# Experts' first product in three two-part float32r terms instead of one float32 product

## The chip, the cores and the metric

One core of one Trainium2 chip runs the whole program. The metric is device time in microseconds (us) of one execution; a kernel's time is the median of several. Engines are named as in the profile: PE is TensorE (PEld its weight loads, PEq or PEldq its sequencer, which works through the instruction stream), DVE is VectorE, ACT is ScalarE, POOL is GpSimd, SP only issues transfers.

## The reference, cut to what matters

```python
xn = layernorm(x)                                  # x: 4 x 1024 x 256, float32
x = x + attention(xn, W_qkv, b_qkv, W_out, b_out)  # 16 heads of 16, rotary embedding
      + ffn(xn)
# ffn: 16 experts, each token goes to 4 of them, and 2 shared experts
weights, idx = gate(xn, w_gate)                    # grouped top-4 of sigmoid scores
g = silu(einsum('th,efh->tef', xn, w1_e))          # h = 256, f = 128
u = einsum('th,efh->tef', xn, w3_e)
routed = einsum('tef,ehf,te->th', g * u, w2_e, combine)
shared = swiglu(xn, w1_s, w3_s, w2_s)
```

All inputs and the result are float32.

## The kernel before, in words

The program is written engine by engine, with semaphores between them, in four stages. Stage A normalises the tokens, projects them to queries, keys, values and routing scores, and stores them. Stage B is the attention: 16 groups of 4 heads, 16 steps each; for a step PE computes row maxima candidates (L1098) and scores (L1109) from tiles `kt` and `qt` of the type float32r, and multiplies the exponentials with the values (L1121, float32); DVE takes the maxima (L1048), ACT the exponentials (L1022). Beside it POOL plans the routing and sends every token's row four times, once for each of its experts, to `s_xg`, so that the rows of an expert lie together; each row carries its destination as a 257th number. SP loads all experts' weights `w13` (w1 and w3 side by side, 256 columns for an expert and each half of h) in one transfer during the first group (L898).

Stage C runs the routed experts over 144 tiles of 128 rows. For tile k: SP loads the rows into `xg` (L1174); PE transposes them into PSUM (`turn`, L1347, two instructions); ACT copies the result to `xt` (L1284); PE multiplies it with the expert's `w13` (`up`, L1354, two matmuls of 256 columns, of which the trace shows two records each); ACT computes the silu (L1290), DVE the gated product (L1308); PE transposes that (`turn_h`, L1362), DVE copies it to `ht` (L1303); PE multiplies with `w2` (`down`, L1367); DVE copies the result to `ys` (L1298); POOL turns the destination into an integer (`place`, L1268) and scatters the tile to `s_y` (`store`, L1274). Which expert a tile belongs to is known only at run time: PE's sequencer loads four numbers at a time from `eid` (`look_up`, L1338, a TENSOR_LOAD), and computes the address of the weights from them ahead of each matmul on `w13` or `w2` (`chosen`, L1341; in the trace one FUSED_REGOPS each).

Every engine walks through the tiles in a fixed order with lags, written by hand: in step n PE does turn(n), down(n-4), turn_h(n-3), up(n-1); DVE output(n-4), turned(n-3), gated(n-1) and at some steps a piece of the attention's normalisation (L1326); ACT turned(n), silu(n-1). The step is a loop body of eight on PE, ACT and POOL (`steps`), with a branch at its end (L123), and is written out on DVE and SP (`straight`). An instruction that waits holds up all that stand behind it on its engine. Stage D gathers each token's four results, adds the shared experts and the attention's projection, and stores.

Of the kernel before, what the change touches and what calls it, by code (L numbers as in the profile page):

```python
# [14 lines left out]
F32 = mybir.dt.float32  # L15
# [7 lines left out]
P = 128  # L23
# [7 lines left out]
NS = 2  # L31
# [106 lines left out]
def stage_a(nc, x, w_qkvg, b_qkv, rope, s_q, s_k, s_v, s_xn, s_xt, keep, first):  # L138

    W = 3 * C + E  # L140
    with ExitStack() as ctx:
# [40 lines left out]
        w_in, c_in, b_in, b3_in = sem("w_in"), sem("c_in"), sem("b_in"), sem("b3_in")  # L182
        id_ok, ones_ok, bp_ok = sem("id_ok"), sem("ones_ok"), sem("bp_ok")
# [10 lines left out]
        mats_ok = sem("mats_ok")  # L194
# [9 lines left out]
        def _(sp):  # L204
# [4 lines left out]
            for n in range(3):  # L209
                sp.dma_start(bias3[n:n + 1, :], bparts[n][:]).then_inc(b3_in, 16)  # L210
# [44 lines left out]
        def _(pool):  # L255
# [3 lines left out]
                                    pattern=[[-1, P]], channel_multiplier=1).then_inc(id_ok, 1)  # L259
            nc.gpsimd.memset(ones3[:], 1.0).then_inc(ones_ok, 1)  # L260
            nc.gpsimd.memset(vst[:], 1.0).then_inc(ones_ok, 1)

            nc.gpsimd.memset(keep["ones"][:], 1.0).then_inc(mats_ok, 1)
# [3 lines left out]
                                    pattern=[[1, P]], channel_multiplier=-1).then_inc(mats_ok, 1)  # L267
            pool.wait_ge(mats_ok, 2)
            for buf in range(2):
                for par in range(2):  # L270
                    rows = slice(par * LANE + LANE // 2, (par + 1) * LANE)
                    nc.gpsimd.memset(first["kt"][buf][rows, :, :].bitcast(F32), -1.0).then_inc(mats_ok, 1)
            pool.wait_ge(mats_ok, 6)
# [106 lines left out]
        def _(act):  # L380
# [4 lines left out]
            act.wait_ge(ones_ok, 2)  # L385
# [53 lines left out]
        def _(pe):  # L439
            pe.wait_ge(id_ok, 1)  # L440
            pe.wait_ge(ones_ok, 1)
            pe.wait_ge(w_in, 16)
            pe.wait_ge(b3_in, 48)
# [321 lines left out]
def stage_b(nc, s_q, s_k, s_v, s_m, s_o, s_xn, s_xg, w13, w2, w_out, b_out, keep, first):  # L765
# [5 lines left out]
    with ExitStack() as ctx:  # L771
# [27 lines left out]
        plan = {n: sb("p_" + n, sh, d) for n, sh, d in (  # L799
            ("ca", [P, NT, PAD + E], F32), ("cb", [P, NT, PAD + E], F32), ("rank", [P, NT, E], F32),  # L800
            ("ws", [P, NT], F32), ("rws", [P, NT], F32),
            ("itok", [P, NT * TOPK], I32), ("tok", [P, NT, TOPK], F32),
            ("s0", [P, NT, E], F32), ("s1", [P, NT, E], F32), ("itile", [P, 2], I32), ("ijt", [P, E], I32), ("jt", [P, E], F32), ("pad", [P, E], F32),
            ("d0", [P, E], F32), ("d1", [P, E], F32), ("inside", [P, E], F32), ("vacant", [P, E], U32),
            ("tile", [P, 2], F32), ("ifull", [P, NT], I32), ("full", [P, E, NT], F32), ("c0", [P, E], F32),
            ("c1", [P, E], F32), ("nt", [P, E], F32), ("off", [P, E], F32), ("pos", [P, NT, E], F32),
            ("prod", [P, NT, TOPK, E], F32),
            ("le", [P, 2, E], F32), ("eidf", [P, 2], F32), ("eidc", [P, 2], I32), ("filled", [P, NT], F32),
            ("slot", [P, 2, TOPK], U32), ("rows", [P, 2, TOPK, RW], F32))}
# [786 lines left out]
```

## Time and the profile before

| what | value |
|---|---|
| three runs, median (lowest to highest) | 1216.29 us (1216.06 to 1218.3) |
| span of the profiled execution | 1217.1 us |
| PE busy | 1150.2 us (95%) |
| DVE busy | 959.9 us (79%) |
| ACT busy | 750.6 us (62%) |
| POOL busy | 578.9 us (48%) |
| stage C, first to last product on `w13` | 848.5 to 1094.4 us |

### The profile page before, as it was taken

The page shows a single profiled execution, that of the slowest core. Times are in us where ns is not written, and L with a number is a line of the kernel's source. Part 1 is how long each engine was busy: PE and PEld are TensorE (multiplying, and loading weights), DVE is VectorE, ACT ScalarE, POOL GpSimd, SP SyncE. Part 2 cuts the span into 40 slices and gives each one's busy share as a digit, 9 for nine tenths or more (in the row PEclk, how much of TensorE's full clock was granted, in tenths as well). Part 3 has the DMA queues.
Part 4 walks back from the last instruction along what each step waited for, and adds up shares of the span by engine and source line. Part 5 has one row for each costly group of instructions (what it writes and reads, how often), then busy time and mean ns, then how long its engine had stood idle before and what let it go on. Part 6 is the DMA issues. An engine that isn't in the chain of part 4 may idle for free. (4 is left out here: it accounts for less than half of the span.)

```text
span 1217.1 us, 27786 instructions
## 1 busy us (share of the span) xinstructions
PE 1150.2 (95%) x8310; PEld 582.5 (48%) x8311; DVE 959.9 (79%) x1451; ACT 750.6 (62%) x1568; POOL 578.9 (48%) x861
## 2 busy tenths in 40 slices
PE   4999767999999999999999999998999999998998
PEld 2555422333333333333333333333788887875665
DVE  6575685999999999999999999970555555556888
ACT  3666303888888888888888888887333333330000
POOL 6999947354465653232322323231576666661000
PEclk9999955999999999999999999999999999999999
DMA  6466743454435453343324332402777666655765
GB/s 221 156 202 216 224 110 140 180 163 125 126 106 145 125 143 86 87 109 96 94 80 117 89 95 79 103 29 64 215 225 228 205 204 213 194 165 185 234 220 173
DMA packets 127288, 181.74 MB, mean 149 GB/s; under 512 B 41441, under 2 KB 88929, under 8 KB 125282
## 3 DMA queue, kind: packets, MB, share of 16 engines
q1 hardware_dynamic: 111842, 138.55, 39.6%
q0 software_dynamic: 15360, 42.04, 10.0%
q8 instruction: 55, 0.90, 0.3%
q14 instruction: 31, 0.25, 0.1%
HBM read 99.71 MB, written 80.81 MB: 148 GB/s over the span
## 5 line engine op out<-in xcount | busy, mean ns | idle before, releaser
L1048 DVE TENSOR_REDUCE mx<-pm 128x1 f32<-128x1024 f32 x512 | 620.6, 1222 | 31.4 <-PE pm L1098 30.6
L1022 ACT ACTIVATE pr<-pst 128x512 f32<-128x512 f32 x1024 | 556.6, 596 | 86.3 <-PE pst L1109 34.9
L1098 PE MATMUL pm<-kt,qt 48*128 48x512 f32 x1024 | 386.6, 461 | 13.4 <-DMA qt<-s_q 8.0
L1109 PE MATMUL pst<-qt,kt 50*128 50x512 f32 x1024 | 377.7, 449 | 6.5 <-DMA qt<-s_m 6.5
L1121 PE MATMUL po<-pr,vt 128*17 128x256 f32 x4096 | 322.9, 388 | 9.9 <-ACT osb L1032 9.6
L1098 PEld LDWEIGHTS pm<-kt,qt 48*128 48x128 f32 x1024 | 157.1, 192 | 237.5 <-DVE mx L1048 173.1
L1274 POOL DMA_INDIRECT s_y<-ys_c,slot_c x144 | 139.6, 969 | 85.7 <-issue 46.4
L1121 PEld LDWEIGHTS po<-pr,vt 128*17 128x17 f32 x4096 | 69.0, 95 | 198.9 <-issue 110.3
L1109 PEld LDWEIGHTS pst<-qt,kt 50*128 50x128 f32 x1024 | 152.8, 186 | 18.8 <-ACT pr L1022 10.9
L950 POOL DMA_INDIRECT s_xg<-p_rows,p_slot x128 | 125.2, 978 | 56.0 <-issue 29.8
L1354 PE MATMUL pd<-w13s,xt_c 128*128 x576 | 149.5, 382 | 0.4 <-ACT xt_c L1284 0.4
L1308 DVE TENSOR_TENSOR hb_c<-pd,sg_c 128x128 f32<-128x128 f32 x144 | 42.0, 292 | 121.0 <-ACT sg_c L1290 102.2
L1290 ACT ACTIVATE sg_c<-pd 128x128 f32<-128x128 f32 x144 | 40.0, 278 | 155.1 <-PE pd L1354 155.1
L928 POOL CAST mp<-mx 128x16 fp32r<-128x16 f32 x32 | 6.4, 199 | 264.1 <-DVE mx L1048 264.1
L1354 PEld LDWEIGHTS pd<-w13s,xt_c 128*128 128x128 f32 x576 | 99.1, 192 | 18.7 <-issue 0.6
L1367 PE MATMUL c_pY<-w2s,ht_c 128*128 x288 | 89.5, 393 | 4.1 <-DVE ht_c L1303 3.4
L1298 DVE COPY ys_c<-c_pY 128x256 f32<-128x256 f32 x144 | 60.7, 422 | 19.4 <-PE c_pY L1367 15.1
L1443 ACT ACTIVATE sg_d<-pd 128x512 f32<-128x512 f32 x16 | 9.6, 599 | 95.4 <-PE pd L1386 86.5
L457 PE MATMUL pQ<-wsb,xt_a 128*128 128x512 f32 x128 | 66.2, 641 | 0.0
L1473 DVE SCALAR_TENSOR_TENSOR spare<-yg,wk,spare 128x256 f32<-128x256 f32 x128 | 62.1, 485 | 4.6
L366 DVE TENSOR_TENSOR stg<-pR,stg 128x512 fp32r<-128x512 f32 x32 | 22.0, 691 | 47.6 <-ACT stg L432 45.9
L1284 ACT ACTIVATE xt_c<-pd 128x256 f32<-128x256 f32 x144 | 55.1, 383 | 5.6 <-PE pd L1347 4.7
(188 smaller groups left out, 1169.5 us busy)
## 6 DMA issues: line engine op xcount, KB each, us to landing
xg<-s_xg SPq DMA_DIRECT2D x144, 128.5 KB
yg<-s_y SPq DMA_DIRECT2D x32, 512.0 KB, 3.9
s_q<-stg SPq DMA_DIRECT2D x32, 256.0 KB
s_k<-stg SPq DMA_DIRECT2D x32, 256.0 KB
kt<-s_k SPq DMA_DIRECT2D x32, 256.0 KB
qt<-s_q SPq DMA_DIRECT2D x64, 128.0 KB
s_o<-osb SPq DMA_DIRECT2D x32, 256.0 KB, 6.9
w13s<-w SPq DMA_DIRECT2D x1, 4608.0 KB, 14.6
```

The source lines that it names most:

```text
L457: mm = pe.matmul(pQ[t % 2][:, :], xt[:, t, c, :], wsb[:, c, 0:2 * C], start=False, stop=(c == CC - 1))
L950: pool.indirect_dma_start(out=s_xg, out_offset=bass.IndirectOffsetOnAxis(ap=plan["slot"][:, sl, k:k + 1], axis=0), in_=plan["rows"][:, sl, ...
L1022: nc.scalar.activation(pr[:, (k % 2) * 4 + ORDER[i], :], pst[bank(gg, k, i)][:, :], ACT.Exp, scale=SCALE).then_inc(exp_ok, 1)
L1048: nc.vector.tensor_reduce(mx[:, half, col:col + 1], pm[slot][:, :, :].rearrange("p a n -> p (a n)"), AX.X, ALU.max).then_inc(mx_free, 1)
L1098: mm = pe.matmul(pm[slot][:, kk, :], qt[buf][rows, half, pair, qi * P:(qi + 1) * P], kt[buf][rows, pair, kk * 512:(kk + 1) * 512], start=T ...
L1109: pe.matmul(pst[bank(buf, k, i)][:, :], kt[buf][rows, pair, kc * P:(kc + 1) * P], qt[buf][rows, half, pair, :], start=True, stop=True)\
L1121: mm = pe.matmul(po[32 * h:32 * h + VW, cols], vt[buf][:, k % 8, h * VW:(h + 1) * VW], pr[:, (k % 2) * 4 + h, cols], start=(k % 8 == 0 and ...
L1274: pool.indirect_dma_start(out=s_y, out_offset=bass.IndirectOffsetOnAxis(ap=slot[:, t:t + 1], axis=0), in_=ys[:, t, :], in_offset=None).the ...
L1298: nc.vector.tensor_copy(ys[:, t, :], pY[t % 2][:, 0:C]).then_inc(ys_ok, 1)
L1354: mm = pe.matmul(pG[t % 2][:, 0:2 * F], xt[:, t % 2, c, :], w13[:, c, chosen(t), :].rearrange("p a n -> p (a n)"), start=(c == 0), stop=(c ...
L1367: pe.matmul(pY[t % 2][:, 0:C], ht[:, t % 2, :], w2[:, chosen(t), :].rearrange("p a n -> p (a n)"), start=True, stop=True).then_inc(yy_ok, 1)
L1473: ins = v.scalar_tensor_tensor(out=acc[:, k % 4, :], in0=yg[:, k % BUF_Y, n, :], scalar=keep["wk"][:, k, n:n + 1], in1=acc[:, k % 4, :], o ...
```

## The change

It replaces each float32 product of `up` by three float32r products. The weights are split into a high part `w13h` (rounded to float32r) and a low part `w13l` (the rest): during groups 6 to 13 of the attention SP loads an eighth of them each time into the idle `ys` (`raw_weights`), and POOL splits it with a CAST and a subtraction (`split_weights`). The single large load of the first group keeps only the shared experts. In stage C the rows are split too: ACT writes `xh` from PSUM, DVE writes `xl`, the rest (`low`), and `up` issues xh by w13h, xh by w13l and xl by w13h for each half of h. The copy of `down`'s result to `ys` moves from DVE to ACT (`output`). The destinations are stored as integers, and the copy to `slot` moves from POOL, where it stood first in a tile's work, to DVE behind `ht`, three steps later. Memory is shared anew (planning tiles, `yg`, `sg`, `hT` lie in `w13l`), a few semaphores are merged, and the loops of SP and POOL over the attention's groups are written out.

```diff
+            def raw_weights(n):
+                need(sp, keep["w13_ok"], 2 * n)
+                c, e = n // (RAWS // CC), n % (RAWS // CC) * CHUNK
+                sp.dma_start(keep["ys"][:, 0:RAW, :], w13[c * P:(c + 1) * P, e:e + CHUNK, :]).then_inc(raw_in, 16)
...
-                    sp.dma_start(keep["w13"][:], w13.rearrange("(c p) e n -> p c e n", p=P)).then_inc(w_in, 16)
+                    sp.dma_start(keep["w13"][:], w13[:, E:E + NS, :].rearrange("(c p) e n -> p c e n", p=P))\
+                        .then_inc(w_in, 16)
...
+            def split_weights(n):
+                size = CHUNK * 2 * F
+                wait_alone(pool, raw_in, 16 * (n + 1), passed)
...
+                nc.gpsimd.tensor_copy(high, raw).then_inc(keep["w13_ok"], 1)
+                wait_alone(pool, keep["w13_ok"], 2 * n + 1, passed)
+                nc.gpsimd.tensor_tensor(keep["w13l"][:, n * size:(n + 1) * size], raw, high.bitcast(F32), ALU.subtract)\
+                    .then_inc(keep["w13_ok"], 1)
...
-            def place(k, t, j):
-                wait_alone(pool, g_in[t], 16 * (j + 1), passed)
...
-                nc.gpsimd.tensor_copy(slot[:, t:t + 1], xg[:, t, C:RW]).then_inc(slot_ok, 1)
...
-            steps(pool, NX // PER, PER, NX, [(DOWN, store), (0, place)])
+            steps(pool, NX // PER, PER, NX, [(DOWN, store)])
...
-                nc.scalar.activation(xt[:, t % 2, :, :], pT[t % 2][:, 0:C].rearrange("p (c n) -> p c n", c=CC),
-                                     ACT.Copy).then_inc(xt_ok, 1)
+                nc.scalar.activation(xh[:, t % 2, :, :], pT[t % 2][:, 0:C].rearrange("p (c n) -> p c n", c=CC),
+                                     ACT.Copy).then_inc(xh_ok, 1)
+            def output(k, t, j):
+                act.wait_ge(yy_ok, k + 1)
+                need(act, y_out[t], j * 16)
+                nc.scalar.activation(ys[:, t, :], pY[t % 2][:, 0:C], ACT.Copy).then_inc(ys_ok, 1)
...
-            steps(act, NX // PER, PER, NX, [(0, turned), (UP, silu)])
+            steps(act, NX // PER, PER, NX, [(0, turned), (DOWN, output), (UP, silu)])
...
+            def low(k, t, j):
+                dve.wait_ge(xh_ok, k + 1)
+                nc.vector.tensor_tensor(xl[:, t % 2, :, :], pT[t % 2][:, 0:C].rearrange("p (c n) -> p c n", c=CC),
+                                        xh[:, t % 2, :, :].bitcast(F32), ALU.subtract).then_inc(xt_ok, 1)
...
                 nc.vector.tensor_copy(ht[:, t % 2, :], pH[t % 2][:, 0:P]).then_inc(ht_ok, 1)
+                need(dve, y_out[t], j * 16)
+                nc.vector.tensor_copy(slot[:, t:t + 1], xg[:, t, C:RW].bitcast(U32)).then_inc(slot_ok, 1)
...
-            straight(NX, PER, [(DOWN, output), (HT, turned), (UP, gated), (0, normalise)])
+            straight(NX, PER, [(0, low), (HT, turned), (UP, gated), (0, normalise)])
...
+            pe.wait_ge(keep["w13_ok"], 2 * RAWS)
...
-                for c in range(CC):
-                    mm = pe.matmul(pG[t % 2][:, 0:2 * F], xt[:, t % 2, c, :],
-                                   w13[:, c, chosen(t), :].rearrange("p a n -> p (a n)"),
-                                   start=(c == 0), stop=(c == CC - 1))
+                terms = [(c, a, w) for c in range(CC) for a, w in ((xh, w13h), (xh, w13l), (xl, w13h))]
+                for n, (c, a, w) in enumerate(terms):
+                    mm = pe.matmul(pG[t % 2][:, 0:2 * F], a[:, t % 2, c, :],
+                                   w[:, c, chosen(t), :].rearrange("p a n -> p (a n)"),
+                                   start=(n == 0), stop=(n == len(terms) - 1))
```

PE, the last step of stage C's loop body before the change (`pd<-ident,xg` is turn, `c_pY` down, `c_pH` turn_h, `pd<-w13s,xt_c` up; an ISA row is one computation of an address from the expert's number):

```order
L1347 MATMUL pd<-ident,xg 128x128 [waits c_xt_ok,g_in7]
L1347 MATMUL pd<-ident,xg 128x128
L1341 ISA [waits c_ys_ok,c_ht_ok]
L1367 MATMUL c_pY<-w2s,ht_c 128x256
L1362 MATMUL c_pH<-ident,hb_c 128x128 [waits c_ht_ok,c_hb_ok]
L1341 ISA [waits c_hb_ok,c_xt_ok]
L1354 MATMUL pd<-w13s,xt_c 128x256
L1341 ISA
L1354 MATMUL pd<-w13s,xt_c 128x256
```

PE, up in the same step after the change:

```order
L1370 ISA [waits c_hb_ok,c_xt_ok]
L1384 MATMUL pd<-w13h,xh_c 128x256
L1370 ISA
L1384 MATMUL pd<-w13l,xh_c 128x256
L1370 ISA
L1384 MATMUL pd<-w13h,xl_c 128x256
L1370 ISA
L1384 MATMUL pd<-w13h,xh_c 128x256
L1370 ISA
L1384 MATMUL pd<-w13l,xh_c 128x256
L1370 ISA
L1384 MATMUL pd<-w13h,xl_c 128x256
```

Two matmuls and two address computations of up have become six and six; the rest of the step stands as it did.

DVE, some steps of stage C before the change (`hb` is the gated product, one step has a piece of the normalisation, `ot`):

```order
L1308 TENSOR_TENSOR hb_c<-pd,sg_c 128x128 [waits c_hT_ok,c_sg_ok]
L1326 TENSOR_TENSOR ot<-ot,rb 128x512 [waits rb_in1,ot_in]
L1298 COPY ys_c<-c_pY 128x256 [waits yc_out3,c_yy_ok]
L1303 COPY ht_c<-c_pH 128x128 [waits c_yy_ok,c_hT_ok]
L1308 TENSOR_TENSOR hb_c<-pd,sg_c 128x128 [waits c_hT_ok,c_sg_ok]
L1298 COPY ys_c<-c_pY 128x256 [waits yc_out4,c_yy_ok]
L1303 COPY ht_c<-c_pH 128x128 [waits c_yy_ok,c_hT_ok]
```

DVE, steps at the same place after the change:

```order
L1336 TENSOR_TENSOR hb_c<-pd,sg_c 128x128 [waits c_hT_ok,c_sg_ok]
L1354 TENSOR_TENSOR ot<-ot,spare 128x512 [waits rb_in1,ot_in]
L1323 TENSOR_TENSOR xl_c<-pd,xh_c 128x256 [waits c_xh_ok]
L1329 COPY ht_c<-c_pH 128x128 [waits c_yy_ok,c_hT_ok]
L1331 COPY slot_c<-xg 128x1 [waits yc_out4]
L1336 TENSOR_TENSOR hb_c<-pd,sg_c 128x128 [waits c_hT_ok,c_sg_ok]
L1323 TENSOR_TENSOR xl_c<-pd,xh_c 128x256 [waits c_xh_ok]
```

The copy of `ys` is gone, `xl` stands first in a step, now behind a wait for ACT's `xh` instead of one for PE's down, and the one-column copy of `slot` stands between `ht` and `hb`.

## Rows read from the trace of the kernel before

**Rows 1.** The page: engine busy time, and PE's granted clock in 40 slices.

```profile
PE 1150.2 (95%) x8310; PEld 582.5 (48%) x8311; DVE 959.9 (79%) x1451; ACT 750.6 (62%) x1568; POOL 578.9 (48%) x861
...
PEclk9999955999999999999999999999999999999999
```

**Rows 2.** Windows over attention and stage C: busy us (instructions), clock, DMA share.

```profile
160.00:815.00 655.00, 633.84 (x5896) 226.92 (x5900) 624.03 (x550) 542.80 (x1009) 265.50 (x420) 0.96 0.40 111
848.00:1095.00 247.00, 243.91 (x1288) 197.41 (x1287) 140.43 (x447) 88.40 (x289) 163.05 (x280) 0.99 0.66 204
```

**Rows 3.** Source view of L1354: duration ns min/median/max, first and last start.

```profile
L1354 PE MATMUL pd<-w13s,xt_c x576: 379/379/790, 848.5 to 1094.4; 128*128 x192
```

**Rows 4.** Timeline of one tile's step in stage C: start, length, engine, instruction.

```profile
1014.62 0.38 PE L1347 MATMUL pd<-ident,xg 128*128 128x128 f32 x2
...
1014.73 0.30 PEld L1367 LDWEIGHTS c_pY<-w2s,ht_c 128*128 128x128 f32 x2
...
1014.84 0.60 PE L1367 MATMUL c_pY<-w2s,ht_c 128*128 x2
1015.05 0.38 ACT L1284 ACTIVATE xt_c<-pd 128x256 f32<-128x256 f32 x1
...
1015.28 0.27 PE L1362 MATMUL c_pH<-ident,hb_c 128*128 128x128 f32 x1
...
1015.38 1.03 PE L1354 MATMUL pd<-w13s,xt_c 128*128 x4
...
1015.82 0.28 DVE L1303 COPY ht_c<-c_pH 128x128 f32<-128x128 f32 x1
...
1016.25 0.27 PE L1347 MATMUL pd<-ident,xg 128*128 128x128 f32 x1
```

**Rows 5.** Source views of L1341, L61, L1351, window 1014.5 to 1015.2: PE's sequencer.

```profile
L1341 PEldq FUSED_REGOPS  x3: 53/53/68, 1014.5 to 1015.1; - x3
...
L61 PEldq EVENT_SEMAPHORE  x2: 51/51/51, 1014.7 to 1014.9; - x2
...
L1351 PEldq ALU_OP  x1: 32/32/32, 1014.8 to 1014.8; - x1
```

**Rows 6.** Source views of L123, L1338, and weight loads' timeline, at a loop end.

```profile
L123 PEldq ALU_OP  x1: 32/32/32, 1010.1 to 1010.1; - x1
L123 PEldq COMPARE_BRANCH  x1: 207/207/207, 1010.2 to 1010.2; - x1
L123 PEldq FUSED_REGOPS  x1: 53/53/53, 1010.4 to 1010.4; - x1
...
L1338 PEldq TENSOR_LOAD <-eid x1: 333/333/333, 1010.5 to 1010.5; - x1
...
1011.17 0.20 PEld L1347 LDWEIGHTS pd<-ident,xg 128*128 128x128 f32 x2 [0.34 <-issue]
```

**Rows 7.** Timeline of the attention, where PE works on float32r.

```profile
500.23 0.50 PE L1098 MATMUL pm<-kt,qt 48*128 48x512 f32 x1
...
500.34 0.19 PEld L1098 LDWEIGHTS pm<-kt,qt 48*128 48x128 f32 x1
...
500.57 0.40 PE L1098 MATMUL pm<-kt,qt 48*128 48x512 f32 x1
```

**Rows 8.** Groups of instructions: busy us, mean ns of one, idle before.

```profile
L1465 DVE TENSOR_TENSOR spare<-d_pA,spare 128x256 f32<-128x256 f32 x32 | 13.3, 420 | 8.3 <-PE d_pA L1502 8.3
...
L721 DVE TENSOR_TENSOR p_inside<-p_pad,p_tile 128x16 f32<-128x16 f32 x1 | 0.1, 113 | 0.0
...
L1274 POOL DMA_INDIRECT s_y<-ys_c,slot_c x144 | 139.6, 969 | 85.7 <-issue 46.4 <-DVE ys_c L1298 37.1 <-POOL slot_c L1268 1.3
```

**Rows 9.** Source views of L1326, L546 (DVE) and L630 (POOL): ns min/median/max.

```profile
L1326 DVE TENSOR_TENSOR ot<-ot,rb x16: 680/682/726, 924.3 to 1078.8; 128x512 f32<-128x512 f32 x16
...
L546 DVE COPY spare<-g_sc x4: 226/695/1310, 70.9 to 158.5; 128x128 f32 x3, 128x128 f32<-128x128 f32 x1
...
L630 POOL TENSOR_TENSOR p_prod<-p_prod x8: 409/942/2352, 262.1 to 825.2; 128x1024 f32<-128x1024 f32 x2, 128x512 f32<-128x512 f32 x2, 128x256 f32<-128x256 f32 x2, 128x128 f32<-128x128 f32 x2
```

More of the change, by code:

```diff
@@ L271, in _ @@
                     rows = slice(par * LANE + LANE // 2, (par + 1) * LANE)
-                    nc.gpsimd.memset(first["kt"][buf][rows, :, :].bitcast(F32), -1.0).then_inc(mats_ok, 1)
-            pool.wait_ge(mats_ok, 6)
+                    nc.gpsimd.memset(first["kt"][buf][rows, :, :].bitcast(F32), -1.0).then_inc(const_ok, 1)
+            pool.wait_ge(const_ok, 9)
             pool.wait_ge(c_in, 16)
@@ L882, in body @@
                     rows(2 * g + 1, 1, gg)
-                    if isinstance(g, int) and g < 2:
+                    if g < 2:
                         weights(g)
+                    if RAW0 <= g < RAW0 + RAWS:
+                        raw_weights(g - RAW0)
                     if not (isinstance(g, int) and g >= NG - 2):
@@ L906, in weights @@
                     .then_inc(w_in, 16)
-            rounds_last(sp, NG // 2, body)
+            for j in range(NG // 2):
+                body(j)
             for i in range(2):
@@ L997, in body @@
                             split(2 * g + 2 - half, half, place(g, SWITCH - 1 if half else SWITCH + 7, 1))
-                        if isinstance(j, int) and 4 * j + i < 5:
+                        if 4 * j + i < 5:
                             planning(4 * j + i)
+                        if not half and RAW0 <= g < RAW0 + RAWS:
+                            split_weights(g - RAW0)
                         if isinstance(j, int) and j == NG // 2 - 1 and i == 2:
@@ L1003, in body @@
                             send(*tile)
-            for j in range(3):
+            for j in range(NG // 2):
                 body(j)
-            with pool.Fori(3, NG // 2 - 1) as j:
-                body(j)
-            body(NG // 2 - 1)
             for i in range(2):
@@ L1169 @@
 FIRST_XG = 8
+RAW0, RAWS = 6, 8
+CHUNK = CC * E // RAWS
+RAW = CHUNK * 2 * F // C
 def load_slots(eng, s_xg, keep, k, t):
@@ L1385, in shared_up @@
         for c in range(CC):
-            mm = pe.matmul(keep["pd"][u % 2 * 2 + gu][:, :], w13[:, c, E + u % 2, gu * F:(gu + 1) * F],
+            mm = pe.matmul(keep["pd"][u % 2 * 2 + gu][:, :], w13[:, c, u % 2, gu * F:(gu + 1) * F],
                            keep["xT"][b][:, c, g % 2 * QH:(g % 2 + 1) * QH], start=(c == 0), stop=(c == CC - 1))
@@ L1546, in program @@
         stage_a(nc, x, w_qkvg, b_qkv, rope, s_q, s_k, s_v, s_xn, s_xt, keep, first)
-        keep.update(w13=sb("w13s", [P, CC, E + NS, 2 * F]), w2=sb("w2s", [P, E + NS, C]),
+        keep.update(w13h=sb("w13h", [P, CC, E, 2 * F], F32R), w13_ok=ctx.enter_context(nc.semaphore("w13_ok")), w2=sb("w2s", [P, E + NS, C]), w13=sb("w13s", [P, CC, NS, 2 * F]),
                     w_out=sb("wos", [P, CC, C]), b_out=sb("bos", [P, C]), osb=sb("osb", [P, 2, QH]),
-                    xg=sb("xg", [P, FIRST_XG, RW]), slot=sb("slot_c", [P, FIRST_XG], U32), ys=sb("ys_c", [P, 8, C]),
+                    xg=sb("xg", [P, FIRST_XG, RW]), w13l=sb("w13l", [P, CC * E * 2 * F], F32R),
+                    slot=sb("slot_c", [P, FIRST_XG], U32), ys=sb("ys_c", [P, 8, C]),
                     g_in=[ctx.enter_context(nc.semaphore(f"g_in{i}")) for i in range(FIRST_XG)],
```

81 lines of the change are left out of this document (42 added, 39 removed).

## Prediction

> **What bounds the kernel now.** I read the page first: PE is busy for 95% of the span and runs at the full clock in all but two of the 40 slices [rows 1]. The windows then split that by stage: in the attention DVE is busy for 624 of 655 us, in stage C PE for 243.9 of 247 us while DVE, ACT and POOL have room [rows 2]. So work taken from PE in stage C can shorten the kernel, and what is added to POOL or SP during the attention costs nothing as long as DVE's maxima go on. From its first to its last product on w13 stage C takes 245.9 us [rows 3].
>
> The timeline of one tile shows how. From one turn to the next it is 1016.25 - 1014.62 = 1.63 us, made of turn 0.22 (1014.62 to 1014.84), down 0.44 (to 1015.28), turn_h 0.10 (to 1015.38) and up 0.87 (to 1016.25, four records, 0.217 each) [rows 4]. 144 x 1.63 = 235 us; the other 11 us are steps that take longer, at the loop's end above all.
>
> The third thing to look at is not in the busy time: PE's sequencer. In one stretch three address computations, two semaphore instructions and one register instruction start within 0.6 us, at five distances of 0.12 us, though their own lengths are 0.03 to 0.07 [rows 5]. From the loop's first end instruction at 1010.1 to the weight load at 1011.17 nothing but sequencer work stands; the starts of its first four are 0.45 us apart for 0.29 of recorded length, 0.05 to 0.06 on top of each [rows 6]. So I charge a sequencer instruction its record plus 0.06 us. Before the change a normal step has three address computations (0.053, 0.053, 0.068) and about five others (0.03 to 0.05), 0.41 + 8 x 0.06 = 0.89, with the matmuls' own dispatch 0.9 to 0.96. A loop of eight adds the branch and two loads of 0.333, with what surrounds them about 1.5 us, 0.19 per tile. The sequencer thus needs 1.1 of 1.63 us, and PE loses time only at the loop's end (0.34 us idle, "issue") [rows 6].
>
> **The change, part by part.** *Up on the array.* What does a float32r matmul cost? In the attention the first one starts with its load at 500.23, streams from 500.34 (where the next load starts) and the second starts at 500.57: 0.23 us for 512 columns, half of that, 0.11 us, for 256 [rows 7]. The load of 128 columns takes 0.11 us as well (500.23 to 500.34), so it must hide completely. It can: down's first load starts at 1014.73 under turn's second matmul, and down's matmul starts at 1014.84 [rows 4]; a load of 0.11 behind a matmul of 0.11. Six terms are then 6 x 0.11 = 0.66 us against 0.87, and a step would fall from 1.63 to 1.42 us on the array.
>
> The Trainium skill's page "TensorE: Matmul & The Clock Gate", Part 3, The mechanism, says that a weight load overlaps with matmuls in flight only if it goes to other rows of the array. By that rule six terms would be 6 x 0.22 = 1.32 us and the step 2.08. The trace disagrees: both loads above use the same rows as the matmul that runs, and are hidden.
>
> *Up on the sequencer.* Each added matmul brings an address computation of its own, four more per tile. One costs 0.053 to 0.068 + 0.06 plus the matmul's dispatch, 0.11 to 0.145; I take 0.13, near the measured distance of 0.12. Four are 0.52 us (0.45 to 0.58). The sequencer's need per tile rises from 1.12 (1.09 to 1.15) to 1.64 (1.54 to 1.73) us, above the array's 1.42. It becomes the bound: 144 x 1.64 = 236 us. This is where the array's gain of 30 us goes.
>
> *DVE.* It loses the copy of ys and gains xl, which reads PSUM and SBUF for 128x256 elements: 0.42 [rows 8], against about the same for the old copy. The slot copy is not in the trace; nothing below 0, by the smallest DVE row 0.113 [rows 8], at most 0.28 (ht, 128 columns) [rows 4]; I take 0.12. Work per tile about 0.42 + 0.28 + 0.12 + 0.29 = 1.11, below 1.64. The order matters more: xl comes 0.43 (ACT's start after turn) + 0.38 + 0.03 = 0.84 us after turn's start [rows 4], ends at 1.26, and ht at 1.5. PE's sequencer wants ht 0.1 us after the next turn's start, at 1.64 + 0.1. It just fits, with 0.2 to spare. A step with a piece of the normalisation puts 0.68 us [rows 9] ahead of the next xl, which is then 0.5 late, and ht with it; behind it waits all of PE's stream. There are 16 such steps; half of them fall where the loads of expert numbers or the branch leave that time anyway, so 8 x 0.5 = 4 us.
>
> *ACT.* 0.38 for the output copy makes 1.04 us per tile; it finishes before the silu is wanted. Nothing.
>
> *POOL and SP in stage C.* POOL loses the place copy and keeps 0.97 us of scatter issue per tile [rows 8], nothing gained since it doesn't bound. Since slot is now copied three steps later, SP reloads an xg buffer some 4 steps ahead of its use, about 6.5 us, instead of 7. A stop of SP's queue for the reciprocals' round trip at tile 40 may show once: 0 to 3 us, I take 1.5.
>
> *The attention.* The splits cost POOL a cast and a subtraction of 1024 columns each, at most 2 x 2.35 us [rows 9], eight times; POOL is idle for 60% of that stage [rows 2], and its next duty there comes a quarter of a group, some 10 us, later. The loads are 0.5 MB each in place of one of 4.6 MB. Without that cover it would be up to 38 us; with it nothing. Merged semaphores and shared memory: nothing, all are waited for in the order in which they come. Stage D has the same instructions.
>
> *Sum.* Stage C: 236 + 4 + 1.5 = 241.5 instead of 245.9, 4 us less; the span 1217.1 becomes 1213, the median 1216.3 becomes **1212 us**. With the sequencer's bounds 144 x (1.54 to 1.73) + 5.5 = 227 to 255, that is 1197 to 1225; toward both ends it leans on every term being off the same way, so this case's own range is 1203 to 1222. The kernel gets slower once a step takes more than (245.9 - 5.5) / 144 = 1.67 us in the mean.
>
> **The rivals.** *The array stays the bound* (0.12): the sequencer is hidden, for instance because address computations overlap with dispatch. The step is 1.42 to 1.45, and stage C loses 144 x 0.2 = 29 us, gives back some 4 at the branches: 1190. For it speaks that PE is idle for 3 us only in stage C; against it that the idle time at the loop's end is exactly where the sequencer has most to do [rows 6].
>
> *The chain xh, xl, ht decides* (0.15): ht is late in every step, not only in the 16, since xl waits for ACT, whose silu stands ahead of xh. That takes some 0.1 us more per step than the sequencer alone, 144 x 0.1 = 14 us: 1226, slower. It decides if ht comes later than 1.74 us after turn's start; I find 1.5.
>
> *The slot copy waits for POOL* (0.06). A DVE copy between SBUF tiles took 0.226 us once and up to 1.31 in stage A, where POOL's operations ran beside it [rows 9]. Should it wait for the 0.97 us scatter issue in stage C, 0.3 us on average would fall on the chain in many steps: 144 x 0.15 = 22 us, 1234. Against it: DVE's normalisation, two SBUF inputs, took 680 to 726 ns in all 16 cases beside POOL's scatters [rows 9]. The Trainium skill, "SBUF — State Buffer", section "Who interferes with whom", gives the rule behind this: a DVE copy that uses both ports and a GpSimd instruction lock each other out. The slow copies agree with it; no row here shows it for a copy of one column.
>
> *The loads don't hide under float32r matmuls* (0.03): a step of 2.08, 144 x 0.45 = 65 us more, 1277. Against it stand the two hidden loads [rows 4, 7].
>
> *The sum of small things comes to nothing* is part of the likeliest case, since 2.4 us either way can't be told from no change (0.2%, 1213.9 to 1218.7).
>
> **How the numbers follow.** The likeliest case, the sequencer as the bound, has 0.62; its range of 1203 to 1222 puts 0.37 of that below 1213.9, 0.14 between and 0.11 above 1218.7. With the array's 0.12 on the fast side, 0.15 + 0.06 + 0.03 on the slow side, and 0.02 left over, added to no change along with 0.04 of the chain's case (if it costs only 0.03 per step): faster 0.49, same 0.2, slower 0.31. The range leaves out most of the array's case, and the two dearest ones: 1200 to 1228, which also holds the chain's.
>
> **What would show it.** In the changed kernel's trace: L1370's address computations, 1008 in place of 432, at distances of 0.12 to 0.14 us in up; L1384 with 864 matmuls of about 0.27 us whose starts lie 0.12 to 0.14 apart, not 0.11; steps of 1.42 to 1.5 us, longer by 0.5 and 1.1 where numbers are loaded; PE's idle time in stage C from 3 us to some tens, put down to "issue"; no change up to the attention's end. I am wrong if the matmuls of up stand 0.11 us apart and a step is 1.42 (array), if the sequencer's ISA for down waits for ht in most steps (chain), or if the slot copy's mean is above 0.3 us (port).

## The result and the profile after

The changed kernel takes 1225.79 us (median of 4 runs, 1223.46 to 1227.44) against 1217.26 us of the kernel before (4 runs, 1216.06 to 1218.3): the ratio is 1.0082, 95% interval 1.006 to 1.0104. It is slower by 8.5 us. I had forecast 1212 us, on the fast side, with 1226 inside the range but as the price of another mechanism.

The profiled execution took 1224.67 us with a span of 1221.9 us. The page of the kernel after, busy times and PE's granted clock, beside [rows 1]:

```profile
PE 1137.5 (93%) x8597; PEld 590.5 (48%) x8599; DVE 969.5 (79%) x1595; ACT 805.4 (66%) x1712; POOL 577.3 (47%) x733
...
PEclk9999956999999999999999999999999999999999
```

The windows over the attention and stage C (columns as in [rows 2]), and the source views of two of `up`'s three forms (the first form has its first matmul, the second its last) and of two DVE lines:

```profile
160.00:815.00 655.00, 634.47 (x5939) 227.49 (x5936) 624.52 (x551) 546.91 (x1017) 296.90 (x440) 0.97 0.40 111
848.00:1100.00 252.00, 230.63 (x1555) 202.99 (x1555) 148.70 (x588) 139.71 (x424) 135.55 (x140) 1.00 0.64 198
```

```profile
L1384 PE MATMUL pd<-w13h,xh_c x288: 277/363/574, 844.0 to 1099.2; 128*128 x144
L1384 PE MATMUL pd<-w13h,xl_c x288: 274/283/416, 844.6 to 1099.4; 128*128 x144
...
L1323 DVE TENSOR_TENSOR xl_c<-pd,xh_c x144: 359/424/426, 843.5 to 1097.2; 128x256 fp32r<-128x256 f32 x144
...
L1331 DVE COPY slot_c<-xg x144: 140/143/145, 848.7 to 1101.8; 128x1 uint32<-128x1 uint32 x144
```

PE has 13 us less work in the whole kernel and is idle more: in stage C it is busy for 230.6 of 252 us, where it was busy for 243.9 of 247. From the first to the last product of `up` stage C now takes 255.3 us (844.0 to 1099.4, rounded) instead of 245.9 [rows 3], 9.4 us more, which is the loss. (The profiled spans differ by 4.8 us only, because the attention ended 4.9 us earlier in this execution; the section on the reasons comes back to it.)

The timeline of PE in stage C shows one step that holds the loop's end, and behind it a normal one:

```profile
1011.82 0.37 PE L1384 MATMUL pd<-w13h,xh_c 128*128 x1
...
1012.51 0.30 PE L1384 MATMUL pd<-w13h,xl_c 128*128 x1
1013.57 0.43 PE L1376 MATMUL pd<-ident,xg 128*128 128x128 f32 x2 [0.76 <-issue]
...
1014.45 0.36 PE L1384 MATMUL pd<-w13h,xh_c 128*128 x1
...
1014.65 0.28 PE L1384 MATMUL pd<-w13l,xh_c 128*128 x1
...
1014.77 0.28 PE L1384 MATMUL pd<-w13h,xl_c 128*128 x1
...
1014.89 0.28 PE L1384 MATMUL pd<-w13h,xh_c 128*128 x1
...
1015.01 0.28 PE L1384 MATMUL pd<-w13l,xh_c 128*128 x1
...
1015.13 0.29 PE L1384 MATMUL pd<-w13h,xl_c 128*128 x1
...
1015.97 0.36 PE L1384 MATMUL pd<-w13h,xh_c 128*128 x1
```

The normal step is 1015.97 - 1014.45 = 1.52 us (median of all 1.54), the one with the branch 2.63 (median 2.62; a load of expert numbers stands in it too); the step that only loads expert numbers takes 2.06 (median). Before they were 1.63, 1.92 and 1.63. So the array's gain is there in the normal step, 0.09 us of the 0.21 that I had forecast for the array, and the two long steps of each eight give back 0.70 + 0.43 = 1.13 us (by the medians) against 6 x 0.09 = 0.54.

What the sequencer does in that normal step, from 1014.2 to 1015.8:

```profile
L1370 PEldq FUSED_REGOPS  x8: 53/58/68, 1014.2 to 1015.8; - x8
...
L61 PEldq EVENT_SEMAPHORE  x4: 51/51/51, 1015.1 to 1015.7; - x4
...
L1380 PEldq ALU_OP  x1: 32/32/32, 1015.6 to 1015.6; - x1
```

The eighth address computation belongs to the next step. The seven others, four semaphore instructions and one register instruction have about 0.65 us of records and fill the step: (1.54 - 0.65) / 12 = 0.074 us on top of each by the median step, with the dispatch of the matmuls between them in it. The first six of the computations by themselves, the same view up to 1015.0, stand (1014.9 - 1014.2) / 5 = 0.14 us apart, as do those of all tiles (median 0.137):

```profile
L1370 PEldq FUSED_REGOPS  x6: 53/58/68, 1014.2 to 1014.9; - x6
```

Of PE's own waits between 850 and 1080 us, "issue" stands ahead of everything else:

```profile
PE pd L1376 <- issue: 11.8, 22, 1.0
PE pd L1376 <- DVE xl_c L1323: 4.1, 9, 0.9
PE c_pY L1397 <- DVE ht_c L1329: 3.2, 10, 0.7
PE pd L1376 <- DMA xg<-s_xg: 1.0, 1, 1.0
```

These lines can't tell how often the sequencer itself waited for `ht`, since such a wait is called "issue" (see ys_on_dve). The times of single records can: an address computation of down that waited for `ht` starts 0.04 us after `ht` ends. That is so in 23 of the 144 tiles here, and the median distance is 0.14 us. In the kernel before it was so in 124 tiles, where it cost little: the array still had work, and PE waited for `ht` 8 times, 2.0 us in all.

### The profile page after: what moved, and what is told of

It is laid out like the page before. It is cut to its first block and busy times, and to the rows that moved or that the text cites. A ratio compares the mean times of both kernels' runs of the same rounds, so it can differ in the third digit from the quotient of the medians.

```text
span 1221.9 us, 28205 instructions
## 1 busy us (share of the span) xinstructions
PE 1137.5 (93%) x8597; PEld 590.5 (48%) x8599; DVE 969.5 (79%) x1595; ACT 805.4 (66%) x1712; POOL 577.3 (47%) x733
## 5 line engine op out<-in xcount | busy, mean ns | idle before, releaser
L1323 DVE TENSOR_TENSOR xl_c<-pd,xh_c 128x256 fp32r<-128x256 f32 x144 | 60.6, 421 | 62.4 <-ACT xh_c L1305 60.0
L1397 PE MATMUL c_pY<-w2s,ht_c 128*128 x288 | 93.7, 407 | 4.4 <-DVE ht_c L1329 4.2
L1384 PE MATMUL pd<-w13h,xh_c 128*128 x288 | 94.0, 326 | 0.8 <-DVE xl_c L1323 0.8
L1384 PE MATMUL pd<-w13h,xl_c 128*128 x288 | 84.4, 293 | 0.0
L1384 PE MATMUL pd<-w13l,xh_c 128*128 x288 | 83.0, 288 | 0.0
L1376 PE MATMUL pd<-ident,xg 128*128 128x128 f32 x288 | 56.5, 278 | 20.2 <-issue 12.0
L1305 ACT ACTIVATE xh_c<-pd 128x256 fp32r<-128x256 f32 x144 | 55.0, 383 | 26.5 <-PE pd L1376 26.2
L1311 ACT ACTIVATE ys_c<-c_pY 128x256 f32<-128x256 f32 x144 | 55.3, 384 | 23.1 <-PE c_pY L1397 16.8
L1475 ACT ACTIVATE w13l<-pd 128x512 f32<-128x512 f32 x16 | 9.6, 597 | 91.7 <-PE pd L1416 86.5
```

Of the source, the lines that this page charges most:

```text
L1311: nc.scalar.activation(ys[:, t, :], pY[t % 2][:, 0:C], ACT.Copy).then_inc(ys_ok, 1)
L1323: nc.vector.tensor_tensor(xl[:, t % 2, :, :], pT[t % 2][:, 0:C].rearrange("p (c n) -> p c n", c=CC), xh[:, t % 2, :, :].bitcast(F32), ALU. ...
L1376: mm = pe.transpose(pT[t % 2][:, c * P:(c + 1) * P], xg[:, t, c * P:(c + 1) * P], ident[:])
L1384: mm = pe.matmul(pG[t % 2][:, 0:2 * F], a[:, t % 2, c, :], w[:, c, chosen(t), :].rearrange("p a n -> p (a n)"), start=(n == 0), stop=(n == ...
L1397: pe.matmul(pY[t % 2][:, 0:C], ht[:, t % 2, :], w2[:, chosen(t), :].rearrange("p a n -> p (a n)"), start=True, stop=True).then_inc(yy_ok, 1)
```

## The experiments

Theory A: PE's sequencer bounds stage C, and what counts is how many instructions it has. Theory B: the chain xh, xl, ht on ACT and DVE. Theory C: the array. Theory D, added later: a matmul whose address stands in a register is slow itself. Stage C is taken from the source view of `up`, first to last matmul; it has none of the run-to-run differences of the attention in it, but each figure is of one execution. Steps are medians over the eighteen groups of eight tiles, from one tile's first matmul of `up` to the next tile's. Ratios are to the kernel before, on the same chip; every interval leaves out 1, though most differences are below 2%.

| kernel | stage C, us | normal / load / branch step, us | median, us | ratio (95%) |
|---|---|---|---|---|
| before | 245.9 | 1.63 / 1.63 / 1.92 | 1215.0 to 1217.3 | |
| after | 255.3 | 1.54 / 2.06 / 2.62 | 1225.8 | 1.0082 (1.006 to 1.0104) |
| one_address | 236.1 | 1.48 / 1.49 / 1.90 | 1206.1 | 0.9926 (0.9904 to 0.9947) |
| share | 238.9 | 1.48 / 1.62 / 2.24 | 1212.6 | 0.9967 (0.9945 to 0.999) |
| share_straight | 232.0 | 1.48 / 1.89 / no branch | 1204.9 | 0.992 (0.9901 to 0.994) |
| before_plus8 | 320.8 | 2.03 / 2.63 / 3.12 | 1294.0 | 1.0652 (1.0623 to 1.0681) |
| after_straight | 241.3 | 1.48 / 1.94 / no branch | 1213.9 | 0.9976 (0.9958 to 0.9994) |
| share_straight4 | 232.7 | 1.48 / 1.51 / no branch | 1205.1 | 0.9899 (0.9865 to 0.9933) |
| small_pieces | 235.5 | 1.48 / 1.54 / no branch | 1209.2 | 0.9949 (0.993 to 0.9968) |
| before_plus4 | 264.3 | 1.63 to 1.72 / 1.93 / 2.51 | 1233.2 | 1.015 (1.0119 to 1.0182) |
| ys_on_dve | 269.2 | 1.58 to 1.76 / 2.08 / 2.60 | 1240.4 | 1.0204 (1.0176 to 1.0232) |
| before_straight | 242.1 | 1.63 / 1.63 / no branch | 1210.3 | 0.9961 (0.9947 to 0.9976) |
| small_pieces_later | 230.1 | 1.48 to 1.53 / 1.55 / no branch | 1201.8 | 0.9882 (0.9855 to 0.9909) |

### Fewer address computations: one_address and share

```diff
-                for n, (c, a, w) in enumerate(terms):
+                e = chosen(t)
+                for n, (c, a, w) in enumerate(terms):
...
-                                   w[:, c, chosen(t), :].rearrange("p a n -> p (a n)"),
+                                   w[:, c, e, :].rearrange("p a n -> p (a n)"),
```

This is share: up has four register instructions instead of six address computations, and two of the four are short ones, with a record of 0.03 us. one_address has `w13h[:, 0, e, :]` in the last line and one computation.

> The changed kernel with one address computation per tile for up's six matmuls instead of six: all six read the same 256 columns of w13h of the chosen expert, so the sum is not the expert's product, while the array's work (six loads, six matmuls of 256 columns) stays. Theory A (PE's sequencer bounds stage C): five computations fewer, 5 x 0.14 = 0.70 us per tile; the sequencer's 1.54 us of a normal step falls to 0.84, below the array's 1.42, only the step with the branch stays longer at 1.9; per eight 7 x 1.42 + 1.9 = 11.9 us, stage C 214 us plus some 6 for the normalisation = 220 instead of 255, the kernel near 1190. Theory B (the chain xh, xl, ht on ACT and DVE decides): nothing of it is changed, 1226 as the changed kernel. Theory C (the array: float32r matmuls and loads cost more than 0.11 us each): likewise 1226.

> The changed kernel with the chosen expert's value taken once per tile in up, so that the two matmuls that read the same part of w13h share an address: four computations per tile instead of six, two of them a single register instruction. Theory A (sequencer): 2 x 0.14 + 2 x 0.02 = 0.32 us less per tile; a normal step falls to the array's 1.42, the step with the register load to 1.75, that with the branch to 2.3: per eight 6 x 1.42 + 1.75 + 2.3 = 12.6 us, stage C 227 plus some 6 = 233 instead of 255, the kernel 1202 to 1206, faster than both kernels. Theory B (chain) and C (array): 1226, unchanged.

Source view of `up` in one_address, and in share:

```profile
L1385 PE MATMUL pd<-w13h,xh_c x576: 276/281/576, 845.3 to 1081.3; 128*128 x192
```

```profile
L1385 PE MATMUL pd<-w13h,xh_c x288: 277/363/561, 851.1 to 1089.7; 128*128 x144
```

Both shorten stage C, by 19 and 16 us, with the array's and the other engines' work untouched. B and C would have had it unchanged and fall as the bound of the changed kernel. But both gave less than I wrote for A (236.1 us for 220, 238.9 for 233): the normal step stops at 1.48 us, not at 1.42, and steps behind a piece of the normalisation stay at 1.96 or more. The kernel before has such steps at the same 16 tiles (1.96 to 2.08 us), so they are no cost of the change.

### PE's part written out: share_straight, after_straight, share_straight4, before_straight

```diff
-            steps(pe, NX // PER, PER, NX, [(0, look_up), (0, turn), (DOWN, down), (HT, turn_h), (UP, up)])
+            straight(NX, PER, [(0, look_up), (0, turn), (DOWN, down), (HT, turn_h), (UP, up)])
```

share_straight also has LOOK = 8; its load of eight numbers overwrites those that down and up of the tiles before still need, so these tiles are multiplied with another expert's weights.

> As the kernel with shared addresses, with PE's part of stage C written out straight instead of in a loop of eight steps, and the expert numbers loaded eight at a time instead of four: no branch, no computed semaphore thresholds, one register load per eight tiles. Theory A (sequencer): the two long steps of each eight go, every step is the array's 1.42 to 1.45, stage C 144 x 1.43 + 6 = 212 us instead of 255, the kernel near 1183; should the straight code have to be fetched more slowly than it is used, it shows as idle time of PE. Theory B and C: 1226 less at most the branch's 18 x 0.5 = 9 us, 1217.

> The changed kernel with PE's part of stage C written out straight instead of in a loop of eight; all six address computations per tile stay. Theory A (sequencer's count of instructions): the twelve register instructions per eight tiles that compute semaphore thresholds go (12 x 0.1 / 8 = 0.15 us per tile) and so does the branch (1.1 us per eight): a normal step needs 1.54 - 0.15 = 1.39 us, below the 1.48 that the array showed in the runs so far, the step with the register load 1.9; per eight 6 x 1.48 + 2 x 1.75, stage C 223 to 228 plus 6 to 8 for the normalisation = 229 to 236, the kernel 1200 to 1208. Theory D (a matmul with a register's address is itself slower, so that it is the six of them and not the number of all instructions): a normal step stays at 1.54, only the branch goes: 144 x 1.54 + 18 x 0.5 + 7 = 238, the kernel 1208 to 1211.

> The changed kernel with shared addresses and PE's part straight, expert numbers loaded four at a time as in both kernels. Theory A: every normal step at the array's 1.48, the step after a register load 1.6, steps behind a piece of the normalisation 1.96: 144 x 1.48 + 36 x 0.12 + 16 x 0.48 + some 6 for the first and last steps = 231 to 234 us, the kernel 1204 to 1208. Theory D: the same.

> The kernel before with PE's part of stage C written out straight instead of in a loop of eight. Theory A: the sequencer had 0.5 us to spare per normal step there, so only the step with the branch gets shorter, from 1.92 to 1.63 us: 18 x 0.29 = 5 us less, 1210 to 1213, where the changed kernel lost 14 us of stage C by the same edit. If the loop itself cost something in every step, it would be as much here, 14 us less: 1202.

The timeline of PE in share_straight4, one step:

```profile
1014.34 0.37 PE L1385 MATMUL pd<-w13h,xh_c 128*128 x1
1014.55 0.28 PE L1385 MATMUL pd<-w13l,xh_c 128*128 x1
1014.67 0.28 PE L1385 MATMUL pd<-w13h,xl_c 128*128 x1
1014.78 0.28 PE L1385 MATMUL pd<-w13h,xh_c 128*128 x1
1014.90 0.28 PE L1385 MATMUL pd<-w13l,xh_c 128*128 x1
1015.01 0.28 PE L1385 MATMUL pd<-w13h,xl_c 128*128 x1
1015.13 0.38 PE L1376 MATMUL pd<-ident,xg 128*128 128x128 f32 x2
1015.35 0.60 PE L1398 MATMUL c_pY<-w2s,ht_c 128*128 x2
1015.79 0.27 PE L1393 MATMUL c_pH<-ident,hb_c 128*128 128x128 f32 x1
1015.82 0.36 PE L1385 MATMUL pd<-w13h,xh_c 128*128 x1
```

Nothing is idle in it: 0.79 us for up, 0.22 for turn, 0.44 for down, 0.03 until up follows turn_h. This is the array's own step, 1.48 us. (Two of each eight steps stay longer, at 1.60 and 1.69 us; why is open.)

share_straight came out at 232.0 us for 212 expected (1204.9 us for 1183). Its normal step is the array's too, but 0.06 us above the 1.42 of that sum, its load of eight numbers makes one step in eight 1.89 us long, and one step of 4.06 us is SP's stop, of which more below.

after_straight keeps all six computations, and its normal step falls to the same 1.48 us once the threshold computations are gone: so D falls, and it is the number of the sequencer's instructions. The steps with a register load stay long, though, 1.94 us: by my estimate of 1.39 us a sequencer could make good 0.09 us in a step of 1.48, not the 0.5 us of a load, and the trace leaves it even less: medians of 1.46 to 1.57 us from up's first address computation to the next tile's in the normal steps between two loads. I had overlooked that, hence 241.3 instead of 229 to 236 (1213.9 us for 1200 to 1208). With two computations fewer in share_straight4 the steps with a load take 1.51 and 1.55 us, and the one behind every second load 1.69. The same edit is worth 14.0 us to the changed kernel and 3.8 us to the kernel before, as A says. No cost of fetching the straight code shows: the normal steps are 1.48 us in the three changed kernels and 1.63 in before_straight.

### More register instructions in the kernel before: before_plus8, before_plus4

```diff
+            extra = pe.alloc_register("extra")
+            pe.reg_mov(extra, 0)
+
+            def more(t):
+                for _ in range(4):
+                    pe.reg_mul(extra, extra, expert[t])
+                pe.reg_alu(extra, extra, expert[t], ALU.bitwise_and)
```

`more(t)` stands behind each of turn's two transposes and ahead of and behind turn_h's; before_plus4 lacks the last line. The register stays 0 and is added to an address at the end of the stage.

> The kernel before with eight more register instructions per tile on PE's sequencer (four fused groups of four multiplications and four single ones, on a register that is read only at the end), nothing else changed. Theory A (a register instruction costs its record plus 0.055 to 0.06 us, and the sequencer has 0.5 us to spare per tile): +0.82 to 0.95 us of need per tile, 1.93 to 2.06 us against the array's 1.63, stage C 278 to 297 us instead of 246, the kernel 1249 to 1268. Theory B and C (the sequencer's work is hidden behind the array or overlaps with it): 1217, unchanged.

> The kernel before with four more fused groups of register instructions per tile (two of them take up a threshold computation, so that it is 25 more instructions per eight tiles), nothing else changed. Theory A: the kernel with eight more showed normal steps of 2.03 us; without its four single instructions that is 2.03 - 4 x 0.1 = 1.63, just the array's own step, but the two long steps of each eight are then bare: 1.63 + 0.5 and 1.63 + 1.1 us. Per eight 8 x 1.63 + 1.6 = 14.6, stage C 263 us instead of 246, the kernel 1230 to 1237. Theory B and C (array or chain): they fell with the first four runs; by them 1217.

Source views of `up` in before_plus8 and in before_plus4:

```profile
L1362 PE MATMUL pd<-w13s,xt_c x576: 379/379/635, 846.8 to 1167.6; 128*128 x192
```

```profile
L1361 PE MATMUL pd<-w13s,xt_c x576: 379/379/790, 842.7 to 1107.0; 128*128 x192
```

With not one matmul, copy or transfer more, the kernel before gets 75 us of stage C longer, and 18 us with the smaller dose. So the sequencer's instructions decide as soon as its 0.5 us to spare per step are used up. In before_plus8 the down computations that wait for `ht` fall from 124 to 8 tiles: `ht` is ready long before the sequencer asks for it. The normal step of before_plus8 is 2.03 us, as expected; the sum was too low (320.8 us for 278 to 297) since I had not added the two long steps (+0.6 and +1.1 us per eight) in full. With them, before_plus4 came out at 264.3 for 263 expected.

### The chain on DVE: ys_on_dve

```diff
             def output(k, t, j):
-                act.wait_ge(yy_ok, k + 1)
-                need(act, y_out[t], j * 16)
-                nc.scalar.activation(ys[:, t, :], pY[t % 2][:, 0:C], ACT.Copy).then_inc(ys_ok, 1)
+                dve.wait_ge(yy_ok, k + 1)
+                need(dve, y_out[t], j * 16)
+                nc.vector.tensor_copy(ys[:, t, :], pY[t % 2][:, 0:C]).then_inc(ys_ok, 1)
...
-            straight(NX, PER, [(0, low), (HT, turned), (UP, gated), (0, normalise)])
+            straight(NX, PER, [(0, low), (DOWN, output), (HT, turned), (UP, gated), (0, normalise)])
```

> The changed kernel with the copy of ys back on DVE, behind xl and ahead of ht in DVE's order, instead of on ACT. DVE's work per tile rises from 1.14 to 1.55 us, and ht comes some 0.4 us later behind turn_h. Theory A (sequencer): the normal step of 1.54 us leaves next to nothing beside 1.55 us of DVE work, so between no change and +0.05 us per step, 1226 to 1233; PE's address computation for down should now wait for ht in many steps. Theory B (the chain xl, ht already set the step in the changed kernel): its 0.4 us is added to every step, 144 x 0.4 = 58 us, 1280.

The waits of PE's weight loads between 870 and 1090 us, in ys_on_dve:

```profile
PEld pd L1376 <- issue: 17.4, 26, 1.0
PEld c_pY L1397 <- issue: 14.7, 59, 0.6
PEld pd L1376 <- DVE xl_c L1323: 2.8, 3, 0.9
```

and in the kernel after:

```profile
PEld pd L1376 <- issue: 18.6, 27, 1.2
PEld c_pY L1397 <- issue: 4.5, 11, 0.6
PEld pd L1376 <- DVE xl_c L1323: 4.0, 4, 1.1
```

Neither expectation holds: 13.9 us, between A's 7 and B's 58. Now down's weights come late 59 times instead of 11, though "issue" and not DVE is named: it is the sequencer that waits for ht, ahead of its address computation. By the records that is so in 100 of 144 tiles instead of 23, and a sequencer with no time to spare passes each delay on to the next tile. So the bound of the changed kernel is the sequencer, but the chain lies only some 0.1 us behind it (0.14 - 0.04), and moving the copy of ys to ACT was worth 14 us. That 0.42 us more on DVE cost 0.1 us per step and not 0.3 fits with the order of the program, in which the `ht` that a turn's step delays is wanted one step later, so that the chain spans two steps: (0.42 - 2 x 0.1) / 2 = 0.11. This is argued; no run tests it.

### The steps of 1.96 us: small_pieces, small_pieces_later

On top of share_straight4:

```diff
-                if late or not 0 <= n < PIECES:
+                if late > 3 or not 0 <= n < PIECES:
                     return
                 c, m = n % CC, n // CC
-                cols = slice(m * QH, (m + 1) * QH)
+                cols = slice(m * QH + late * P, m * QH + (late + 1) * P)
...
-                nc.vector.tensor_tensor(ot[:, c, cols], ot[:, c, cols], rb[:, n % 2, :], ALU.mult).then_inc(on_ok, 1)
+                part = nc.vector.tensor_tensor(ot[:, c, cols], ot[:, c, cols], rb[:, n % 2, late * P:(late + 1) * P], ALU.mult)
+                if late == 3:
+                    part.then_inc(on_ok, 1)
```

small_pieces_later also has, in SP's `load`:

```diff
-                if k >= NORM and (k - NORM) % 6 == 0 and (k - NORM) // 6 < PIECES:
+                if k >= NORM and (k - NORM) % 6 == 3 and (k - NORM) // 6 < PIECES:
```

> As the kernel with shared addresses and straight PE code, with each piece of the normalisation (128x512, 0.68 us on DVE) cut into four of 128x128 on four steps. If the steps of 1.96 us come from the piece that stands ahead of xl on DVE, as I take it, they go: a quarter costs some 0.2 us, and DVE has 0.3 us to spare per step; 16 x 0.48 = 7.7 us less, 1198 to 1201. If they come from something else at those steps (SP's loads of the reciprocals, contention of the transfers), they stay: 1204 to 1208.

> As the kernel with the normalisation cut into quarters, with SP's loads of the reciprocals for a piece issued three steps later. Reading of the kernel with quarters: its last quarter ends three steps later than the whole piece did, SP's load of the next reciprocals waits for it (on_ok), and behind that load in SP's queue stand the loads of xg, which come late every twelve tiles (8.7 us of waits in 8 places instead of 3.4 in 2). If so, the waits fall back to about 3 us in 1 to 3 places, stage C falls from 235.5 us to 226 to 229, and the kernel to 1198 to 1202, the fastest of all. If the late loads have another cause (contention of the transfers at those tiles), the waits stay at 8 to 9 us and the kernel at 1207 to 1211.

What PE waited for between 850 and 1080 us (us, times, longest), in small_pieces:

```profile
PE pd L1378 <- DMA xg<-s_xg: 8.7, 8, 2.5
```

and in small_pieces_later:

```profile
PE pd L1378 <- DMA xg<-s_xg: 4.8, 3, 2.5
```

Neither expectation held for small_pieces (1209.2 us for 1198 to 1201, or for 1204 to 1208). The quarters took the 1.96 us steps away but not the time: stage C grew by 2.8 us, and PE waited for `xg`, mostly at every twelfth tile. SP's load of the next reciprocals waits for the last quarter, and the loads of rows stand behind it. Issued three steps later, nearly half of these waits goes, 4.8 us being left for 3 expected. That bears the reading out in the main, and this is the fastest kernel, 1201.8 us, 1.2% (0.9 to 1.45) faster than the kernel before. Its interval overlaps that of share_straight4.

## Why the prediction was wrong

**The bound: right.** "The sequencer's need per tile rises ... above the array's 1.42. It becomes the bound." one_address, share, before_plus8 and before_plus4 show it by leaving the other engines' work alone.

**The step that failed: the sequencer's need of 1.64 us per tile.** By the prediction's own count the need came out at (255.3 - 5.5) / 144 = 1.73 us, at its upper bound and beyond the 1.67 from which the kernel gets slower. Of my terms, the loop's extras were right: 0.19 us per tile, and (0.52 + 1.08) / 8 = 0.20 measured. So was the rest, 5.5 us for normalisation and SP's stop, against 255.3 - 143 x (1.54 + 0.20) = 6.5. By tiles, taking each step against the median at its place in the loop, the 16 normalisation steps make 4.0 us of that for 4 forecast, though the kernel before pays 5.0 at the same tiles, and the stage's first thirteen steps make 1.7 that the sum did not have. What was too small is the normal step: 0.93 + 4 x 0.13 = 1.45 forecast, 1.54 measured. Its two parts are the price of an address computation with its matmul, 0.14 us instead of 0.13 (4 x 0.01 = 0.04 us; in the kernel before up's two computations do stand 0.13 us apart), and the rest of the step, 1.54 - 4 x 0.14 = 0.98 instead of 0.93 (0.05 us). 0.09 us x 144 = 13 us, nearly the whole distance from 241.5 to 255.3. It came from "its record plus 0.06 us", read off four instructions at the loop's end, whose starts [rows 6] shows only to 0.1 us (0.4 us from first to last, where the prediction has 0.45); the twelve of a normal step show 0.074, the matmuls' dispatch included. The distances of 0.12 us in [rows 5] are of a sequencer that partly waited and of semaphore instructions too; the number needed was that of computation to computation.

**A forecast too near its break-even.** My own break-even of 1.67 us stood 0.03 above the forecast of 1.64, a mean over 144 tiles whose price per instruction was known to 0.015 us. The direction hung on that, and 0.31 for slower was too little for it. That the likeliest case had the right bound and the wrong direction is this one term.

**The array's step: 1.42 forecast, 1.48 measured** (share_straight4). The float32r matmuls start 0.12 us apart and not 0.11, which is the whole 0.06: [rows 7] gave 0.23 / 2 = 0.115, and the sum took 0.11. That the second starts 0.20 us behind the first is no further cost, since the first starts only 0.03 us behind turn_h, and 0.23 is turn_h's 0.11 and a matmul's 0.12. The array's step didn't decide the result but takes 0.06 x 144 = 9 us off what removing computations gives. By the normal steps alone the array gains 143 x (1.63 - 1.48) = 21 us, not the 29 of the rival "the array stays the bound"; 13 us were reached in share_straight4 and 16 in small_pieces_later, the rest going mainly to SP's stop and to the steps of 1.60 and 1.69 us.

**The weight loads are hidden**, as forecast: a load record stands behind each of the six matmuls, which still start 0.12 us apart. The Trainium skill's page "TensorE: Matmul & The Clock Gate", Part 3, The mechanism, lists loads as overlapping with matmuls in flight only when they go to other rows of the array. The trace disagrees, six times per tile. The same section also lets a load into a background weight buffer be pulled ahead; no run here can show which buffer a load went to.

**The chain** (rival, 0.15, 1226 us) gives the measured time nearly to the microsecond and is not the reason; the agreement is luck. Its sign was to be that the sequencer's computation for down waits for ht in most steps: it does in 23 of 144. In share, where the chain is as it was, the step is 0.06 us shorter. But it stood closer than the 0.2 us that I had found, at some 0.1.

**The slot copy and POOL's port** (0.06): it takes 140 to 145 ns in all 144 cases beside 139 us of scatters, so it never waited. The Trainium skill's page "SBUF — State Buffer", section "Who interferes with whom", has a DVE copy in a two-port mode and a GpSimd instruction shut each other out; this copy of one column of integers showed none of it.

**SP's stop**: 1.5 us forecast, 0.2 found. At tile 38, whose step holds the branch, the trace has 1.89 us before (no stop) and 2.86 after, where this step takes 2.62 elsewhere. In share_straight4, without a branch, it is 5.06 instead of 1.55, with PE idle for 3.1 us for `xg`. On the whole it grows as PE gets faster: none in ys_on_dve, 3.69 us in after_straight, 4.06 to 4.90 in share_straight, share and one_address. But before_straight, whose stage C is as short as after_straight's, has 1.63 there, so it isn't PE's speed alone. The copy of slot three steps later, which holds back the reloading of `xg`, fits, but no run tests it. Right after that stop the window shows PE's granted clock (third figure from the end) at its lower level (1.2 GHz) for 3.4 us, and the step behind it takes 2.77 us, with up's matmuls 0.21 us apart instead of 0.12. Windows in share_straight4, with the stop and right after it:

```profile
909.00:914.40 5.40, 2.33 (x18) 2.02 (x17) 1.51 (x7) 1.26 (x4) 2.19 (x3) 1.00 0.79 202
914.40:917.80 3.40, 3.40 (x15) 2.88 (x14) 1.40 (x5) 1.41 (x4) 0.97 (x1) 0.51 0.78 269
```

**The attention: unchanged, as forecast.** DVE's last maximum stands at 808.8 us in the profile after and 4.9 us later before, but this is not the change's doing. Windows from 158 to 228 us in before_straight, whose attention is that of the kernel before (PE's granted clock is the third figure from the end):

```profile
158.00:228.00 70.00, 58.45 (x310) 23.06 (x310) 56.11 (x51) 25.86 (x49) 42.70 (x52) 0.66 0.47 159
```

and in share, whose attention is that of the kernel after:

```profile
158.00:228.00 70.00, 56.51 (x254) 22.07 (x254) 51.90 (x56) 20.71 (x39) 42.57 (x52) 0.58 0.37 108
```

Their last maxima stand at 808.4 and 815.8 us. It goes with how long PE's granted clock stays at its lower level (1.2 GHz) at the attention's start, in kernels of either kind (between 130 and 217 us: 58.0 us in before_straight and in the kernel after, 64.9 in the kernel before, 68.3 in share).

## What to carry to other kernels

An address that the program computes anew at run time costs the sequencer time for every matmul, 0.14 us here, so splitting a matmul into three cheap ones can move the bound from the array to the sequencer: count the sequencer's instructions per step as carefully as the columns. Taking the run-time value once and letting matmuls share an address gave 16 us of stage C here, and writing a short loop out, which removes threshold computations and branches, gave 14 us; both together 23. When the sequencer is near the bound, each long step (a branch, a register load) is paid in full, since nothing is left to make it good. And a forecast whose direction hangs on some hundredths of a microsecond per instruction needs that price from many instructions of the same kind, with times finer than 0.1 us.

## What the runs showed of the hardware

- An address computation and its matmul take 0.14 us on PE's sequencer; twelve instructions with 0.65 us of records fill 1.54 us.
- The sequencer's load of four numbers takes 0.33 us, that of eight 0.60, here in share_straight; by these two sizes that is 0.066 us for each further number:

```profile
L1367 PEldq TENSOR_LOAD <-eid x17: 589/596/710, 857.9 to 1065.0; - x17
```

- The loop's end with the load of four numbers that follows it makes a step 1.1 us longer when the sequencer is the bound (the load alone 0.5), and 0.3 when the sequencer has 0.5 us per step to spare.
- float32r matmuls of 256 columns on 128 rows go at 0.12 us each, loads of their weights hidden. At the lower granted clock (0.51 in the window) they go at 0.21.
- A register instruction that waits for a semaphore starts 0.04 us after the copy that it waited for, and the array's idle time behind it is called "issue", without that copy's name: 59 such waits in ys_on_dve for 11 in the kernel after.
